# Attention with four heads' keys in separate 32-row tiles, and without filler matmuls

## The chip, the cores and the metric

The kernel runs on all 8 cores of one Trainium2 chip. Each core does the same program on its own data: it owns half of one sequence (512 of 1024 tokens), and the cores exchange nothing. The metric is the device time of the slowest core in microseconds. Engines are named as in the profile: PE is TensorE (PEld its weight loads), DVE is VectorE, ACT is ScalarE, POOL is GpSimd, and SP is the engine whose queue issues the DMAs.

## The reference

One layer in Macaron form, on x of shape (4, 1024, 128), all in float32:

```
x = x + 0.5 * ffn(layernorm(x))
x = x + attn(layernorm(x))
x = x + 0.5 * ffn(layernorm(x))

attn: q, k, v = x @ Wq + bq, x @ Wk + bk, x @ Wv + bv     16 heads of 8 columns
      q, k = rope(q), rope(k)
      p = softmax(q k^T / sqrt(8));  out = (p v) @ Wo + bo
ffn:  8 experts (128 -> 512 -> 128, gelu), every expert computed,
      summed with the top-2 gate weights
```

## The kernel before, in words

Three phases follow one another: `ffn_phase` over all 1024 tokens of the sequence, `attention_phase` for the core's 512 queries against 1024 keys, and `ffn_phase` again over the 512 own tokens. Between phases all engines meet. Inside a phase each engine runs its own list in program order, and semaphores tie them.

**How a head's scores are made.** A head has 8 dimensions. Queries and keys are kept as a high and a low part, so a head takes a slot of 32 rows: 8 dimensions by 4 rows (`ROWS`), three for the parts of the product (`PARTS`) and one for the maximum of each query, which is placed there as a negative column so that the matmul subtracts it. Four heads (`HG`) fill the 128 rows of a query tile. Before, a key tile also has 128 rows, but for one head only: `place_keys` writes the head's slot, and the 96 other rows are zero, so the tile of a half (512 keys) for four heads is 4 x 512 columns. All score and maximum matmuls are therefore 128 rows by 128 columns of weights with 512 moving columns. The key tiles are `kept.own_keys`, `key_more` and `kept.xn_keys`; they are filled with a slot pattern (`slot_rows`, by DVE and ACT) or with zeros and ones (POOL), and then 8-row DMAs place each head's part.

**Rounds.** Attention has four rounds g = 0 to 3 (`G`), each for four heads. A round has 16 positions p (`POS`): 8 key tiles k by two pairs of heads. At each position PE computes the scores of two heads (`score`, L1525), ACT takes the exponential (L1426; in round 3 both heads in one instruction, L1431), and after each second position PE sums the probabilities times the values (`sums`, L1537, four 32-column matmuls side by side). Beside the scores of round g stand the maxima of round g+1 (`maximum`, L1488), which DVE reads with a reduction (L1292): two halves of 512 keys for 16 pairs of head and query tile, 32 units a round, into `neg_max_part`. When all are there DVE joins the halves (`max_columns`, L1300), PE turns them (`turn_max`), and DVE adds them to the queries (`queries_with_max`, L1306), upon which the next round's scores can start. DVE also makes the denominators of the round before in four steps (`den`) and adds a projected result to x.

**The ring.** Seven PSUM banks (`RING`) are shared: 3 for scores and 4 for maxima of one bank each; the eighth is `o_ps` for the sums.

**The start of attention.** `start` lists what comes ahead of round 0: the last maxima of round 0's own half, the turn of the other half's normalised tokens, its key projection (L226), the values (L1454, L1457), and then the maxima of the other half (L1472), each 512 columns. Eight more maxima stand in the tail of the first ffn_phase (`own_maximum`, L1034), out of `OWN_FIRST`. POOL fills the value tiles meanwhile (L1248), while DVE normalises (`att_normalise`, L218).

**Fillers.** `keep_busy` (L251) issues matmuls whose result nobody reads. `BUSY` places them in `start` ahead of a unit, by number; `BUSY_DEN` places 13 between the last sums and the last output. The ffn_phase has its own (`BUSY_FFN`, `BUSY_LOGITS`, `BUSY_HIDDEN`).

## Time and profile before

| | us |
|---|---|
| median of 3 runs | 350.9 (349.96 to 351.15) |
| profiled execution, slowest core (core 4): span | 348.7 |
| spans of the 8 cores | 345.1 to 348.7 |
| PE, DVE, ACT, POOL busy | 311.0, 274.3, 198.7, 138.4 |
| mean granted clock of TensorE, core 4 | 0.934 |

The profiled execution's own time is its span of 348.7 us; the median of the timed runs is 2.2 us above it. Attention takes the stretch from about 147.5 to 286.6 us of the span: its start to 185.9, rounds 0 to 2 to 260.9, round 3 to 282. A timeline row gives start in us, duration in us, engine, line, operation, output<-inputs, shape and count, with idle time before it in brackets. A granted clock of 1.00 is 2.4 GHz, one of 0.50 is 1.2 GHz.

### The profile page before, as it was taken

The page shows a single profiled execution, that of the slowest core. Times are in us where ns is not written, and L with a number is a line of the kernel's source. Part 1 is how long each engine was busy: PE and PEld are TensorE (multiplying, and loading weights), DVE is VectorE, ACT ScalarE, POOL GpSimd, SP SyncE. Part 2 cuts the span into 40 slices and gives each one's busy share as a digit, 9 for nine tenths or more (in the row PEclk, how much of TensorE's full clock was granted, in tenths as well). Part 3 has the DMA queues.
Part 4 walks back from the last instruction along what each step waited for, and adds up shares of the span by engine and source line. Part 5 has one row for each costly group of instructions (what it writes and reads, how often), then busy time and mean ns, then how long its engine had stood idle before and what let it go on. Part 6 is the DMA issues. An engine that isn't in the chain of part 4 may idle for free. (4 is left out here: it accounts for less than half of the span.)

```text
span 348.7 us, 4009 instructions; the slowest of 8 cores (345.1 to 348.7 us)
## 1 busy us (share of the span) xinstructions
PE 311.0 (89%) x1363; PEld 210.7 (60%) x1363; DVE 274.3 (79%) x410; ACT 198.7 (57%) x290; POOL 138.4 (40%) x79
## 2 busy tenths in 40 slices
PE   5878799799978986879998999999998999999974
PEld 2655578578755864646784554554543366788852
DVE  2879998948999999784398998988962066799992
ACT  1655846588565752133204766666667924988760
POOL 2735859979695854080520000100101001254450
PEclk9668889999999995896599999999999999999998
DMA  5837001011230101010221101110000000111101
GB/s 151 250 94 167 30 0 39 0 23 53 46 59 18 37 18 36 2 24 11 33 37 26 32 2 21 24 25 0 0 3 0 2 0 0 65 30 50 40 2 30
DMA packets 12712, 12.93 MB, mean 37 GB/s; under 512 B 1867, under 2 KB 8580, under 8 KB 12564
## 3 DMA queue, kind: packets, MB, share of 16 engines
q1 hardware_dynamic: 12692, 12.68, 14.7%
q8 instruction: 11, 0.18, 0.2%
q14 instruction: 9, 0.07, 0.1%
...
## 5 line engine op out<-in xcount | busy, mean ns | idle before, releaser
L545 POOL TENSOR_TENSOR ffn_h_lo<-ffn_h,ffn_h_hi 128x1024 fp32r<-128x1024 f32 x36 | 97.1, 2714 | 61.7 <-ACT ffn_h_hi L814 61.3
L808 ACT ACTIVATE ffn_h<-ffn_h_ps,kept_b_col 128x512 f32<-128x512 f32 x96 | 61.9, 686 | 30.8 <-PE ffn_h_ps L99 30.7
L1426 ACT ACTIVATE kept_region<-attn_ring_ps 128x512 f32<-128x512 f32 x96 | 50.5, 605 | 40.2 <-PE attn_ring_ps L1525 39.9
L99 PE MATMUL ffn_h_ps<-kept_turned,kept_w_hi 128*128 128x512 f32 x192 | 68.5, 413 | 0.0
L1292 DVE TENSOR_REDUCE kept_neg_max_part<-attn_ring_ps 128x1 f32<-128x512 f32 x96 | 59.8, 680 | 7.9 <-PE attn_ring_ps L1488 7.8
L670 DVE TENSOR_TENSOR ffn_h<-ffn_h,kept_region 128x1024 f32<-128x1024 f32 x28 | 54.9, 1997 | 6.7 <-DMA kept_region<-combine_weights 6.0
L814 ACT ACTIVATE ffn_h_hi<-ffn_h 128x1024 fp32r<-128x1024 f32 x48 | 50.9, 1059 | 11.5 <-DVE ffn_h L670 11.3
L99 PE MATMUL ffn_y_ps<-ffn_h_hi,kept_w_hi 128*128 128x512 f32 x96 | 41.0, 428 | 12.2 <-POOL ffn_h_lo L545 7.7
L99 PEld LDWEIGHTS ffn_h_ps<-kept_turned,kept_w_hi 128*128 128x128 f32 x192 | 37.9, 198 | 9.0
L99 PE MATMUL ffn_y_ps<-ffn_h_lo,kept_w_hi 128*128 128x512 f32 x96 | 40.0, 417 | 0.0
L99 PE MATMUL ffn_y_ps<-ffn_h_hi,kept_w_lo 128*128 128x512 f32 x96 | 39.9, 416 | 0.0
L99 PE MATMUL ffn_h_ps<-kept_turned,kept_w_lo 128*128 128x512 f32 x96 | 39.3, 409 | 0.0
L1274 POOL TENSOR_TENSOR attn_head_sum<-attn_head_sum,attn_den_back 128x512 f32<-128x512 f32 x3 | 3.9, 1297 | 89.1 <-DVE attn_den_back L1325 89.1
L1537 PE MATMUL attn_o_ps<-kept_region,attn_value 128*32 128x512 f32 x256 | 34.1, 604 | 0.8 <-ACT attn_head_sum L1416 0.8
L99 PEld LDWEIGHTS ffn_y_ps<-ffn_h_hi,kept_w_hi 128*128 128x128 f32 x96 | 19.4, 202 | 21.6 <-POOL ffn_h_lo L545 11.7
L1525 PE MATMUL attn_ring_ps<-attn_query_max,attn_key 128*128 128x512 f32 x80 | 32.0, 428 | 0.2
L1525 PEld LDWEIGHTS attn_ring_ps<-attn_query_max,attn_key 128*128 128x128 f32 x80 | 14.6, 188 | 20.3 <-ACT kept_region L1426 12.3
L670 DVE TENSOR_TENSOR ffn_h<-ffn_h,ffn_c_ps 128x1024 f32<-128x1024 f32 x16 | 19.0, 1216 | 6.0 <-PE ffn_c_ps L928 5.0
L1282 DVE TENSOR_REDUCE kept_neg_max_part<-attn_ring_ps 128x1 f32<-128x512 f32 x24 | 14.9, 680 | 9.6 <-PE attn_ring_ps L1472 9.6
L99 PEld LDWEIGHTS ffn_y_ps<-ffn_h_lo,kept_w_hi 128*128 128x128 f32 x96 | 19.2, 200 | 4.7
L99 PEld LDWEIGHTS ffn_y_ps<-ffn_h_hi,kept_w_lo 128*128 128x128 f32 x96 | 19.3, 201 | 4.2
L99 PEld LDWEIGHTS ffn_h_ps<-kept_turned,kept_w_lo 128*128 128x128 f32 x96 | 19.1, 198 | 4.3
...
## 6 DMA issues: line engine op xcount, KB each, us to landing
...
```

What stands on the lines that cost most here:

```text
L99: ins = pe.matmul(out, lhs[a], rhs[b], start=start and n == 0, stop=stop and n == len(pairs) - 1)
L545: pool.tensor_tensor(h_lo[:, i % 2, c], h[:, i % H_RING, c], h_hi[:, i % 2, c].bitcast(F32), ALU.subtract).then_inc(lo_ready, 1)
L670: dve.tensor_tensor(h[:, s, c], h[:, s, c], c_of.unsqueeze(1).to_broadcast([P, UNIT, CH]), ALU.mult).then_inc(scaled, 1)
L808: act.activation(h[:, i % H_RING, c, :], h_ps[:, c, :], ACT.Gelu_apprx_tanh, bias=kept.b1_col[:, e * HC + c:e * HC + c + 1]).then_inc(gelu ...
L814: act.activation(h_hi[:, i % 2, unit(n)], h[:, i % H_RING, unit(n)], ACT.Copy).then_inc(hi_ready, 1)
L1274: pool.tensor_tensor(head_sum[:, s % 2, :], head_sum[:, s % 2, :], den_back[:, :], ALU.mult).then_inc(head_scaled, 1)
L1282: dve.tensor_reduce(neg_max_part[:, h, q, j:j + 1], start_bank(u), AX.X, ALU.max, negate=True).then_inc(start_drained(u), 1)
L1292: dve.tensor_reduce(neg_max_part[:, h, q, j:j + 1], a_bank(n), AX.X, ALU.max, negate=True).then_inc(a_drained, 1)
L1426: act.activation(prob[:, k % 2, pair * PAIR + n, :], s_bank(g * EXPS + PAIR * p + n), ACT.Exp, scale=SCALE).then_inc(exp_done, 1)
L1525: pe.matmul(out, keys[g % len(keys)][k // QT][:, pair * PAIR + n, k % QT * P:(k % QT + 1) * P], query_max[:, g % 2, :], start=True, stop=T ...
L1537: ins = pe.matmul(o_ps[j * SLOT:(j + 1) * SLOT, :], value[:, k, g * HG + j, :], prob[:, k % 2, j, :], start=k == 0, stop=k == KT - 1)
```

## The change

It makes these edits:

- The keys of four heads stand in one tile of 128 rows, each head in its own 32 rows (`first_key`, `key_others`, `key_rest`); the rows that no DMA writes are filled with ones by POOL. Scores and maxima are matmuls over 32 rows (`slot(j)`), with 128 weight columns and 512 moving columns as before.
- The DMAs of keys have 32 rows instead of 8: three a round, and six for round 0 (three of them in the first ffn_phase), instead of 12 to 24 a round.
- A unit of maxima is both halves: two matmuls into two neighbouring banks and one reduction over 1024 elements, straight into `neg_max`; 16 units a round. The maxima of round 0 stay single, but go by query tile first and head second (`own_unit`).
- The ring has 3 banks for scores and two double banks for maxima.
- A maximum matmul stands beside each score matmul, on a head of the other pair; POOL waits for the normalised tokens before it fills keys and values; the slot fills of DVE and ACT go.
- `BUSY` is empty and `BUSY_DEN` is 0. The fillers of the ffn_phase stay.

```diff
-BUSY = {("max", 0, OWN_FIRST): 5, ("turn_xn", 1): 7, ("project", 1): 3, ("turn_max",): 6}
-BUSY |= {("max", 0, n): 2 for n in range(13, 16)} | {("max", 1, n): 1 if n % 4 else 3 for n in range(16)}
-BUSY_DEN = 13
+BUSY = {}
+
+BUSY_DEN = 0
...
+def slot(j):
+    return slice(j * SLOT, (j + 1) * SLOT)
...
+def place_keys(sp, kept, out, g, columns, done, low_waited=None):
+
+    rows = slice(g * P // ROWS, (g + 1) * P // ROWS)
     for r, p in ((0, kept.high), (2, kept.high), (1, kept.low)):
         if p is kept.low and low_waited is not None:
             sp.wait_ge(*low_waited)
-        sp.dma_start(out[j * SLOT + r:(j + 1) * SLOT:ROWS, j, :].bitcast(F32),
-                     p[KEY][rows, part(h)].bitcast(F32)).then_inc(done, 16)
+        sp.dma_start(out[r::ROWS, :].bitcast(F32), p[KEY][rows, columns].bitcast(F32)).then_inc(done, 16)
+
+
+def own_unit(n):
+
+    return divmod(n, HG)
...
-                pe.matmul(own_bank(n), kept.first_query[:, q * P:(q + 1) * P], kept.own_keys[:, j, :],
+                pe.matmul(own_bank(n), kept.first_query[slot(j), q * P:(q + 1) * P], kept.first_key[slot(j), :],
                           start=True, stop=True).then_inc(own_max_filled, 1)
...
-        key_more = ph.sb("key", [P, 4, HG, OWN], F32R)
-        keys = [(kept.own_keys, key_more[:, 0]), (key_more[:, 1], key_more[:, 2]), (kept.xn_keys, key_more[:, 3])]
+        key_others = ph.sb("key_others", [P, OWN], F32R)
+        key_rest = ph.sb("key_rest", [P, G - 1, S], F32R)
...
-        UNITS = HG * QT * 2
+        UNITS = HG * QT
...
         def unit(u):
-            j, rest = divmod(u, 2 * QT)
-            return j, rest // 2, rest % 2
+            q, n = divmod(u, HG)
+            return (2, 0, 3, 1)[n], q
...
-        S_RING = RING // 2
-        A_RING = RING - S_RING
+        S_RING = 3
+        A_BANKS = RING - S_RING
+        A_RING = A_BANKS // 2
...
-                at_once = 3 - p % 2 if g == 0 and p < 12 else 2
+                at_once = 3 if g == 0 and p % 8 == 0 else 1
...
         def _(pool):
-            pool.memset(query[1][:, :].bitcast(F32), 0.0).then_inc(query_filled, 1)
+            pool.memset(query_more[:, :, :].bitcast(F32), 0.0).then_inc(query_filled, 1)
             att_root(pool, kept, 1)
+            pool.wait_ge(kept.xn_ready, 2 * QT)
+            pool.memset(key_others[:, :].bitcast(F32), 1.0).then_inc(others_filled, 1)
+            pool.memset(key_rest[:, :, :].bitcast(F32), 1.0).then_inc(key_filled, 1)
...
-                j, q, h = unit(u)
-                dve.tensor_reduce(neg_max_part[:, h, q, j:j + 1], a_bank(n), AX.X, ALU.max,
+                j, q = unit(u)
+                dve.tensor_reduce(neg_max[:, q, j:j + 1], a_banks(n), AX.XY, ALU.max,
                                   negate=True).then_inc(a_drained, 1)
...
-                pe.matmul(a_bank(n), query[t % 2][:, q * P:(q + 1) * P], keys[t % len(keys)][h][:, j, :],
-                          start=True, stop=True).then_inc(a_filled, 1)
+                j, q = unit(u)
+
+                if h == 0:
+                    wait(pe, a_drained, n - A_RING + 1)
+                if (u, h) == (0, 0):
+                    pe.wait_ge(query_placed[t], 16 * PARTS)
+                    pe.wait_ge(key_placed[t], 16 * PARTS)
+                ins = pe.matmul(a_banks(n)[:, h, :], query[t][slot(j), q * P:(q + 1) * P], key_half(t, h)[slot(j), :],
+                                start=True, stop=True)
+                if h == 1:
+                    ins.then_inc(a_filled, 1)
...
-                pe.matmul(out, keys[g % len(keys)][k // QT][:, pair * PAIR + n, k % QT * P:(k % QT + 1) * P], query_max[:, g % 2, :],
+                j = pair * PAIR + n
+                pe.matmul(out, key_half(g, k // QT)[slot(j), k % QT * P:(k % QT + 1) * P], query_max[slot(j), g % 2, :],
                           start=True, stop=True).then_inc(s_filled, 1)
...
+                    uses = a_uses[g][p][EARLY if (g, p) == (0, 0) else 0:]
+                    beside = uses[:1] if uses and uses[0][1] < UNITS else []
                     for n in range(PAIR):
                         score(g, p, n)
-                        if (g, p) != (0, 0) or n >= EARLY:
-                            take(g, p, n)
-                    for n in range(PAIR, len(a_uses[g][p])):
+                        for t, u in beside:
+                            maximum(t, u, n)
+                    for n in range(len(a_uses[g][p]) - len(uses) + len(beside), len(a_uses[g][p])):
                         take(g, p, n)
```

How the rows of three places move. First PE between the last start maxima and the first scores of round 0, before (L251 is a filler, L1472 a start maximum, L1488 a maximum of round 1, L1476 the turn, L1525 a score):

```order
L251 MATMUL attn_o_ps<-kept_w_hi 128x512
L1472 MATMUL attn_ring_ps<-attn_key,kept_first_query 128x512
L1488 MATMUL attn_ring_ps<-attn_key,attn_query 128x512 x2
L251 MATMUL attn_o_ps<-kept_w_hi 128x512 x6
L1476 MATMUL attn_ring_ps<-kept_cst,attn_max_cols 128x128 x4
L1525 MATMUL attn_ring_ps<-attn_query_max,kept_turned 128x512 x2
```

and after (L1439 is a start maximum, L1455 a maximum of round 1, L1443 the turn, L1496 a score):

```order
L1439 MATMUL attn_ring_ps<-kept_first_key,kept_first_query 128x512 x3
L1439 MATMUL attn_ring_ps<-attn_key_others,kept_first_query 128x512 x16
L1455 MATMUL attn_ring_ps<-attn_key_rest,attn_query 128x512 x4
L1443 MATMUL attn_ring_ps<-kept_cst,attn_max_cols 128x128 x4
L1496 MATMUL attn_ring_ps<-attn_query_max,kept_first_key 128x512
```

The 19 start maxima now follow one another with nothing between them, and four matmuls (two units of two) stand ahead of the turn instead of two.

Next PE in round 1, one tile of keys between two groups of head sums, before (L1537):

```order
L1537 MATMUL attn_o_ps<-kept_region,attn_value 32x512 x4
L1525 MATMUL attn_ring_ps<-attn_query_max,attn_key 128x512
L1488 MATMUL attn_ring_ps<-kept_turned,kept_first_query 128x512
L1525 MATMUL attn_ring_ps<-attn_query_max,attn_key 128x512
L1488 MATMUL attn_ring_ps<-attn_key,kept_first_query 128x512
```

and after (L1508 is the sums):

```order
L1508 MATMUL attn_o_ps<-kept_region,attn_value 32x512 x4
L1496 MATMUL attn_ring_ps<-attn_query_max,attn_key_rest 128x512
L1455 MATMUL attn_ring_ps<-attn_key_rest,attn_query 128x512
L1496 MATMUL attn_ring_ps<-attn_query_max,attn_key_rest 128x512
L1455 MATMUL attn_ring_ps<-attn_key_rest,attn_query 128x512
```

Both go on with the same two lines in turn until eight matmuls stand between the sums: the sequence in a round is the same, and what differs is the rows that each matmul covers. Last PE between the last sums and the second ffn_phase, before:

```order
L1537 MATMUL attn_o_ps<-kept_region,attn_value 32x512 x4
L251 MATMUL attn_ring_ps<-kept_w_hi 128x512 x13
L1548 MATMUL attn_ring_ps<-kept_wo,attn_head_sum 128x128 x4
L1059 UNCONDITIONAL_BRANCH
L860 UNCONDITIONAL_BRANCH
L879 MATMUL ffn_g_bank<-kept_bg_row,kept_ones_row 128x32
L251 MATMUL ffn_h_ps<-kept_w_hi 128x512 x12
L872 MATMUL ffn_t_ps<-kept_cst,kept_xn 128x128 x4
```

and after:

```order
L1508 MATMUL attn_o_ps<-kept_region,attn_value 32x512 x4
L1519 MATMUL attn_ring_ps<-kept_wo,attn_head_sum 128x128 x4
L1054 UNCONDITIONAL_BRANCH
L856 UNCONDITIONAL_BRANCH
L875 MATMUL ffn_g_bank<-kept_bg_row,kept_ones_row 128x32
L249 MATMUL ffn_h_ps<-kept_w_hi 128x512 x12
L868 MATMUL ffn_t_ps<-kept_cst,kept_xn 128x128 x4
```

The row with 13 fillers is gone, and the 12 of the second ffn_phase still stand ahead of its first turn.

## Rows read from the trace of the kernel before

**Rows 1.** The page's own line, its parts 1 and 2.
```profile
span 348.7 us, 4009 instructions; the slowest of 8 cores (345.1 to 348.7 us)
PE 311.0 (89%) x1363; PEld 210.7 (60%) x1363; DVE 274.3 (79%) x410; ACT 198.7 (57%) x290; POOL 138.4 (40%) x79
PEclk9668889999999995896599999999999999999998
```

**Rows 2.** Windows of core 4 in rounds 0 and 3 of attention; columns as in the header.
```profile
core 4: us, PE busy (x) PEld busy (x) DVE busy (x) ACT busy (x) POOL busy (x), PEclk, DMA share, GB/s
200.00:210.00 10.00, 10.00 (x57) 5.33 (x53) 9.54 (x19) 6.62 (x13) 0.00 (x0) 1.00 0.01 2
270.00:280.00 10.00, 10.00 (x59) 3.66 (x57) 0.00 (x0) 9.07 (x11) 0.00 (x0) 1.00 0.01 2
```

**Rows 3.** Timeline of PE: head sums in rounds 1 and 3.
```profile
216.07 1.07 PE L1537 MATMUL attn_o_ps<-kept_region,attn_value 128*32 128x512 f32 x8
219.13 1.07 PE L1537 MATMUL attn_o_ps<-kept_region,attn_value 128*32 128x512 f32 x8
...
270.55 1.07 PE L1537 MATMUL attn_o_ps<-kept_region,attn_value 128*32 128x512 f32 x8
272.67 1.06 PE L1537 MATMUL attn_o_ps<-kept_region,attn_value 128*32 128x512 f32 x8
```

**Rows 4.** Timeline of PE: four 512-column matmuls before attention.
```profile
139.62 1.91 PE L1034 MATMUL ffn_h_ps<-kept_turned,kept_first_query 128*128 128x512 f32 x4
```

**Rows 5.** Timeline of DVE: the maxima and what lies between them.
```profile
173.58 9.66 DVE L1282 TENSOR_REDUCE kept_neg_max_part<-attn_ring_ps 128x1 f32<-128x512 f32 x16 [0.50 <-PE attn_ring_ps L1472]
183.47 0.17 DVE L1300 TENSOR_TENSOR attn_neg_max<-kept_neg_max_part 128x16 f32<-128x16 f32 x1 [0.23 <-DVE kept_neg_max_part L1282]
...
186.93 7.86 DVE L1292 TENSOR_REDUCE kept_neg_max_part<-attn_ring_ps 128x1 f32<-128x512 f32 x13 [1.06 <-PE attn_ring_ps L1488]
226.34 0.67 DVE L1354 TENSOR_TENSOR kept_x_all<-kept_x_all,attn_ring_ps 128x512 f32<-128x512 f32 x1
260.21 0.69 DVE L1306 TENSOR_TENSOR attn_query_max<-attn_query,attn_ring_ps 128x512 fp32r<-128x512 f32 x1 [1.32 <-PE attn_ring_ps L1496]
```

**Rows 6.** Timeline of DVE: the two layernorm applications.
```profile
150.18 3.87 DVE L218 TENSOR_SCALAR kept_xn<-kept_x_all,kept_att_mean_var,kept_att_rstd 128x128 f32<-128x128 f32 x4 [0.26 <-POOL kept_att_rstd L211]
...
289.60 1.12 DVE L605 TENSOR_SCALAR kept_xn<-kept_x_all,ffn_mean_var,ffn_rstd 128x128 f32<-128x128 f32 x4 [1.21 <-POOL ffn_rstd L534]
```

**Rows 7.** Timeline of POOL beside the first of them.
```profile
150.09 1.81 POOL L1248 MEMSET attn_value<- 128x2048 f32 x1
```

**Rows 8.** Timeline of PE from the turn to the first scores.
```profile
155.45 3.56 PE L226 MATMUL attn_ring_ps<-kept_region 128*128 128x512 f32 x4
...
168.14 1.22 PE L251 MATMUL attn_o_ps<-kept_w_hi 128*128 128x512 f32 x2
169.16 0.63 PE L1472 MATMUL attn_ring_ps<-kept_turned,kept_first_query 128*128 128x512 f32 x1
171.72 0.63 PE L1472 MATMUL attn_ring_ps<-kept_turned,kept_first_query 128*128 128x512 f32 x1
...
185.93 0.73 PE L1525 MATMUL attn_ring_ps<-attn_query_max,kept_turned 128*128 128x512 f32 x2 [1.20 <-DVE attn_query_max L1306]
```

**Rows 9.** Windows of core 4 around the clock's steps.
```profile
161.00:162.00 1.00, 1.00 (x7) 0.76 (x6) 0.97 (x2) 0.00 (x0) 0.00 (x0) 1.00 0.04 6
163.00:164.00 1.00, 1.00 (x4) 0.70 (x4) 0.00 (x0) 0.61 (x1) 0.00 (x0) 0.50 0.13 25
175.00:176.00 1.00, 1.00 (x6) 0.79 (x5) 1.00 (x3) 0.00 (x0) 0.92 (x2) 1.00 0.35 49
```

**Rows 10.** Timeline of PE at attention's end and the second layer's start.
```profile
282.13 3.24 PE L251 MATMUL attn_ring_ps<-kept_w_hi 128*128 128x512 f32 x13
287.21 3.02 PE L251 MATMUL ffn_h_ps<-kept_w_hi 128*128 128x512 f32 x12
290.06 1.04 PE L872 MATMUL ffn_t_ps<-kept_cst,kept_xn 128*128 128x128 f32 x4
```

136 lines of the change are left out of this document (49 added, 87 removed).

## The prediction

> **What bounds the kernel now.** I read the page first. PE is busy 311.0 of 348.7 us, DVE 274.3, ACT 198.7, and the granted clock is near full except in the first slices and around slices 15 to 19 [rows 1]. Such shares are means over stages, so I took windows of the stage that changes. In round 0 PE is busy 10.00 of 10 us, DVE 9.54, ACT 6.62; in round 3 PE 10.00, ACT 9.07, DVE 0 [rows 2]. A modelled PE end can flatter it, so the timeline has to say whether PE really runs back to back. It does: the head sums come every 3.06 us in round 1 and every 2.12 us in round 3 [rows 3], and round 1 has four more matmuls in between (8 against 4). That makes 0.94 / 4 = 0.235 us for one 512-column matmul and 3.06 - 8 x 0.235 = 1.18 us for a group of sums (1.07 busy, 0.11 around it). PE sets the pace of rounds 0 to 2. They last from the first score at 185.93 [rows 8] to the end of the last addition to the queries at 260.21 + 0.69 = 260.90 [rows 5]: 75.0 us for 24 key tiles, 3.12 each.
>
> DVE is close behind. A reduction of 512 elements costs 9.66 / 16 = 0.604 us in a row [rows 5], so 96 of them are 58.0 us of those 75.
>
> The start is another regime. At 168 to 172 us the clock is at its lower level and the matmuls are issued back to back: two start maxima with two fillers between are 1.28 us apart, (171.72 - 169.16) / 2, for three matmuls each [rows 8], thus 0.427 us for one of 512 columns at 1.2 GHz. That is the price of the lower level: 0.427 against 0.235.
>
> **What the clock does, by rows.** At 161 to 162 us it is granted 1.00, at 163 to 164 it is 0.50, though PE is shown busy 1.00 in both; what ran up to there were the value products, short matmuls of 128 columns, partly with a single active row. At 175 to 176, with 512-column matmuls over 128 rows back to back, it is 1.00 [rows 9]. So a busy PE by the page is not the same as a PE that keeps its clock: few rows and few columns lost it. The change replaces 128-row matmuls by 32-row ones in the whole of attention and takes away the 128-row fillers that stand between them at the start. No row here shows a 32-row matmul, and this is the unknown on which the sign hangs.
>
> **The change part by part,** against the profiled span of 348.7 us.
>
> 1. Tail of the first ffn_phase: six own maxima on PE at the lower clock, 6 x 0.427 = 2.6 us, as four in 1.91 show [rows 4]. On different 32-row groups two can run at once: -1.3 at best, and the second product behind them may then meet a lower clock for longer. I take -0.8 (bounds -1.9 and 0).
>
> 2. Normalisation: DVE's four operations take 3.87 us beside POOL's fills, and the same four take 1.12 us in the second ffn_phase with POOL idle [rows 6]; the fills are 1.81 us each and lie in the same stretch [rows 7]. POOL now waits until the tokens are normalised, so DVE should need 1.12: -2.75, on the path, since the turn and the projection (L226) wait for it. The fills are now beside DVE's rotation of the keys, three operations with two SBUF inputs; I price that at 0 and bound it by one fill, +1.8. By the Trainium skill (page SBUF — State Buffer, section Who interferes with whom) a VectorE operation with two SBUF inputs is held only by a GpSimd operation that reads SBUF, which a fill does not; by that the bound would be 0, and no run here shows it yet.
>
> 3. Values: 4 tiles a half behind the projection. Before, part of it ran at 2.4 GHz. I take +0.8 for more of it at 1.2 (bounds 0 and +1.6).
>
> 4. Start maxima: the two fillers ahead of the first go (169.16 - 168.14 = -1.0), three units were PE's at 1.28 and become DVE's at 0.604 (3 x 0.68 = -2.0); the 16 after them already ran at DVE's pace, so their fillers were hidden and give nothing. Then DVE reads two double units ahead of the addition to the queries instead of two single ones. A double reduction: at most 2 x 0.604 = 1.21, if nothing is saved, and at least 1.21 - 0.17 = 1.04, if what a DVE operation on 16 elements takes [rows 5] is paid once instead of twice. I take 1.13: two of them less two single ones are +1.05.
> Parts 2 to 4: -2.75 + 0.8 - 1.0 - 2.0 + 1.05 = -3.9. The 6 fillers ahead of the turn were hidden by DVE's joins.
>
> 5. The keys' DMAs become fewer and larger, and SP waits less. The keys of the other half are needed some 7 us after they can be sent: 0, on either side.
>
> 6. Rounds 0 to 2. Four facts: 96 reductions become 48 of 1.13 = 54.2 us (-3.8 of DVE); a score and a maximum stand on different row groups; matmuls of one group still follow one another, so eight matmuls of a tile need at least four matmul times; the sums stay. With the clock low a tile costs PE 4 x 0.427 + 1.07 x 1.82 + 0.11 = 3.77 us, where 1.82 is 0.427 / 0.235. 24 tiles are 90.5 us against 75.0: +15.5. Why low: PE enters round 0 after some 30 us without the fillers, with the values and 32-row matmuls at DVE's pace, and in the round half of its time goes to 32-row matmuls. I take this case. With the clock high a tile is 4 x 0.235 + 1.18 = 2.12 of PE and 2 x 1.13 = 2.26 of DVE plus its other work (the additions of 0.67 and 0.69, the joins of 0.17 [rows 5], the denominators), which I put at some 8 us in three rounds: 62 us or more, and the lower end is about -10. The upper end has no overlap of row groups and a low clock: 8 x 0.427 + 2.06 = 5.5 a tile, 132 us, +57.
>
> 7. Round 3, 17 us at 2.12 a tile: no maxima. With the clock high ACT sets it, busy 9.07 of 10 [rows 2], -1.5; all at the lower clock a tile is 2 x 0.427 + 2.06 = 2.9 with overlap in pairs, +6.3 for eight tiles. The sums fill most of such a tile and nothing makes PE wait, so I expect the clock to come back in it: +1.
>
> 8. The end. The 13 fillers cover DVE's denominators; the last output started right at their end, so leaving them out gives 0.3 at most. But PE then does nearly nothing for 4 us, and the 12 fillers of the second ffn_phase, which stand ahead of the first turn and end there at 290.06 [rows 10], would run at 0.427: 5.1 instead of 2.9 us, +2.2. Together +1.9 (bounds -0.3, and +4 if the first hidden products are slow too).
>
> Sum: -0.8 - 3.9 + 15.5 + 1 + 1.9 = +13.7, a span of 362.4. The median of the runs lies 2.2 above the profiled span: 364.6, and I say 364, 13 above the 350.9 of before.
>
> **The rivals.**
>
> A. The clock comes up in round 0 and stays: PE is busy without pause there at the lower level, and if the clock goes with that as it did with 128-row matmuls, the stretch at 175 us speaks for it [rows 9]. Then part 6 is, with DVE's 62 us and some waiting on two double banks, about 66 us, -9, with +1.5 for a slow entry; part 7 is -1.5, parts 1 and 2 to 4 and 8 as above: -0.8 - 3.9 - 7.5 - 1.5 + 1.9 = -11.8, thus 339. Against it: the value products. This ends on the other side; it decides where the clock is 1.00 by the third key tile of round 0. The Trainium skill stands behind both halves of this case: TensorE: Matmul & The Clock Gate, Part 3 (Packing small matmuls — row/col tiling) gives 3.07 times for four row tiles of 512 columns, and its Part 1 (The HAM clock gate) says that activity releases the throttle; by these the time would be that of this rival, and no run here shows either for 32 rows yet.
>
> B. The row groups do not overlap and the clock is high: a tile stays at 8 x 0.235 + 1.18, part 6 is 0, and the rest is -3.9 + 1.9: 349. For it: two neighbours share the queue and wait on different semaphores, and the double banks are only two. This is the case in which the packing does nothing for time.
>
> C. No overlap and a low clock: +57 in part 6, 405. For it only that a low clock makes every wait worse.
>
> D. The clock swings within the rounds, about half the tiles at each level: (3.77 + 2.75) / 2 = 3.26 a tile, +3, with part 7 at 0: +0.2, and 351 in all.
>
> **Chances.** The forecast 0.55, A 0.25, D 0.08, B 0.07, C 0.05. Within 0.3% (1.1 us) of 350.9 is about what a measurement of this kernel can tell from no change. Faster: A, most of B and a part of D, 0.33. Same: 0.05. Slower: the forecast, C and the rest of D, 0.62. The range: the forecast's own is 355 to 374, by the clock coming up for some tiles below and by slow values and a slow entry of the second layer above; to leave out no more than 2 in 10 it must reach to A: 338 to 375.
>
> **What would show it.** Right: a granted clock of 0.50 in the windows of rounds 0 to 2, head sums some 3.8 us apart there, score matmuls of two row groups starting together, normalisation in 1.1 us, the first score 3 to 5 us earlier, and a clock of 0.50 around the last 12 fillers. Wrong: a clock of 1.00 after the first tiles of round 0, with sums 2.3 to 2.8 us apart; or score and maximum 0.235 or 0.427 us apart, one behind the other, which takes the overlap away; or a DVE reduction of 1024 elements above 1.21 us, which makes DVE the bound at any clock.

## The result and the profile after

The changed kernel takes 383.3 us (median of four runs, 382.57 to 383.75), against 350.6 (349.96 to 351.15) for the kernel before on the same chip: a ratio of 1.0937, with a 95% interval from 1.0915 to 1.0959. The forecast was 364, with a range up to 375. The sign was right, the size was less than half, and the time lies above the range. In what follows a time is the median of all runs of a kernel, while a ratio and its interval leave out the runs that fell in the chip's slower state, so the two need not match to the last digit.

The page of the changed kernel (the slowest core's own line, two of the busy sums, and the granted clock in 40 slices), beside [rows 1]:

```profile
span 381.2 us, 3730 instructions; the slowest of 8 cores (372.9 to 381.2 us)
...
PE 325.8 (85%) x1299; PEld 189.5 (50%) x1299; DVE 271.0 (71%) x358; ACT 192.9 (51%) x287; POOL 135.0 (35%) x72
...
PEclk9589899899999998655555555555555696999999
```

Its windows in rounds 0, 2 and 3, beside [rows 2]:

```profile
core 6: us, PE busy (x) PEld busy (x) DVE busy (x) ACT busy (x) POOL busy (x), PEclk, DMA share, GB/s
200.00:210.00 10.00, 8.98 (x35) 3.33 (x36) 6.88 (x8) 3.44 (x8) 0.00 (x0) 0.50 0.00 0
...
270.00:280.00 10.00, 9.80 (x40) 4.08 (x40) 5.13 (x5) 3.61 (x8) 0.25 (x1) 0.50 0.00 1
300.00:310.00 10.00, 8.58 (x68) 2.02 (x60) 0.00 (x0) 9.53 (x11) 0.30 (x1) 0.93 0.00 0
```

On this core the granted clock is at its lower level (0.50, 1.2 GHz) through all of rounds 0 to 2, with PE shown busy 9.0 to 9.8 of 10 us, where before the clock was 1.00. It comes back only in round 3. Six of the eight cores show the same. On the other two it rises inside the rounds for a while: on core 1 in round 2 (256.5 to 259.9 us, and from 277.0 on), and on core 2 around the end of round 1 (245.8 to 259.4 us):

```profile
core 2: us, PE busy (x) PEld busy (x) DVE busy (x) ACT busy (x) POOL busy (x), PEclk, DMA share, GB/s
250.00:259.00 9.00, 8.32 (x52) 3.21 (x52) 7.92 (x8) 6.35 (x13) 0.00 (x0) 1.00 0.00 0
```

Stage times in us, one profiled execution each. For every boundary the median over the eight cores is taken, and a stage is the difference of two such medians (start: from the last statistics to the first score; a round: to the end of the addition to the queries; end: from the last head sums). Where the cores differ, a row hides it; the text then names the cores.

| kernel | ffn 1 | start | round 0 | round 1 | round 2 | round 3 | end |
|---|---|---|---|---|---|---|---|
| before | 146.7 | 37.0 | 23.8 | 26.1 | 25.0 | 20.7 | 67.1 |
| after | 148.4 | 33.8 | 32.9 | 37.1 | 36.1 | 20.1 | 69.1 |
| tiles_fillers | 148.9 | 51.8 | 32.7 | 34.5 | 31.7 | 19.2 | 67.1 |
| before_no_fillers | 147.2 | 36.4 | 26.1 | 26.1 | 25.0 | 20.7 | 69.5 |
| full_rows | 148.8 | 34.1 | 28.0 | 27.7 | 26.1 | 20.3 | 68.2 |
| before_pool_waits | 145.8 | 33.9 | 23.8 | 26.1 | 25.0 | 20.7 | 67.0 |
| spread | 149.4 | 34.5 | 31.3 | 26.3 | 23.0 | 18.3 | 69.2 |
| spread_halved | 148.6 | 33.8 | 26.7 | 25.0 | 24.5 | 19.3 | 68.1 |

Rounds 0 to 2 are 106.1 us instead of 74.9. That is +31.2, while the median span grew by 30.9 in all; the other stages nearly cancel. Their time per key tile reads off PE's timeline in round 0, beside [rows 3] and [rows 8]:

```profile
188.06 1.94 PE L1508 MATMUL attn_o_ps<-kept_region,attn_value 128*32 128x512 f32 x8
189.92 0.79 PE L1496 MATMUL attn_ring_ps<-attn_query_max,kept_first_key 32*128 32x512 f32 x1
189.92 0.79 PE L1455 MATMUL attn_ring_ps<-attn_key_rest,attn_query 32*128 32x512 f32 x1
189.93 0.80 PE L1496 MATMUL attn_ring_ps<-attn_query_max,kept_first_key 32*128 32x512 f32 x2
190.52 0.63 PE L1455 MATMUL attn_ring_ps<-attn_key_rest,attn_query 32*128 32x512 f32 x2
191.46 0.79 PE L1496 MATMUL attn_ring_ps<-attn_query_max,kept_first_key 32*128 32x512 f32 x1 [0.31 <-ACT kept_region L1393]
191.46 0.79 PE L1455 MATMUL attn_ring_ps<-attn_key_rest,attn_query 32*128 32x512 f32 x1
192.18 1.08 PE L1508 MATMUL attn_o_ps<-kept_region,attn_value 128*32 128x512 f32 x4
```

ScalarE and VectorE in the same tile:

```profile
190.81 2.07 ACT L1393 ACTIVATE kept_region<-attn_ring_ps 128x512 f32<-128x512 f32 x4 [2.27 <-PE attn_ring_ps L1496]
...
191.18 2.37 DVE L1259 TENSOR_REDUCE attn_neg_max<-attn_ring_ps 128x1 f32<-128x1024 f32 x2 [1.79 <-PE attn_ring_ps L1455]
```

Groups of sums start at 188.06 and 192.18: 4.12 us a tile, and this repeats. Three things are to be seen. Matmuls of different row groups start together (189.92, 189.92, 189.93), so the overlap is real. Two maxima of one row group stand 0.59 us apart (189.92, 190.52). And the fourth score, at 191.46, waits for an exponential of line 1393, while ACT itself had been idle for 2.27 us and DVE for 1.79 us: neither of them is full, and the engines wait for each other in a ring.

### The profile page after: what moved, and what is told of

The parts are those of the page before. It is cut to its first block and busy times, and to the rows that moved or that the text cites. A ratio compares the mean times of both kernels' runs of the same rounds, so it can differ in the third digit from the quotient of the medians.

```text
span 381.2 us, 3730 instructions; the slowest of 8 cores (372.9 to 381.2 us)
## 1 busy us (share of the span) xinstructions
PE 325.8 (85%) x1299; PEld 189.5 (50%) x1299; DVE 271.0 (71%) x358; ACT 192.9 (51%) x287; POOL 135.0 (35%) x72
## 5 line engine op out<-in xcount | busy, mean ns | idle before, releaser
L1259 DVE TENSOR_REDUCE attn_neg_max<-attn_ring_ps 128x1 f32<-128x1024 f32 x48 | 57.1, 1222 | 36.0 <-PE attn_ring_ps L1455 36.0
L804 ACT ACTIVATE ffn_h<-ffn_h_ps,kept_b_col 128x512 f32<-128x512 f32 x96 | 62.1, 688 | 33.0 <-PE ffn_h_ps L99 32.9
L99 PE MATMUL ffn_h_ps<-kept_xn_t,kept_w_hi 128*128 128x512 f32 x192 | 69.2, 416 | 0.0
L1508 PE MATMUL attn_o_ps<-kept_region,attn_value 128*32 128x512 f32 x256 | 56.7, 976 | 2.8 <-ACT kept_region L1398 1.4
L1455 PE MATMUL attn_ring_ps<-attn_key_rest,attn_query 32*128 32x512 f32 x96 | 50.7, 705 | 2.0 <-DVE kept_neg_max_part L1249 1.0
L99 PEld LDWEIGHTS ffn_h_ps<-kept_xn_t,kept_w_hi 128*128 128x128 f32 x192 | 38.2, 199 | 9.0
L99 PE MATMUL ffn_h_ps<-kept_xn_t,kept_w_lo 128*128 128x512 f32 x96 | 39.6, 413 | 0.0
L1496 PEld LDWEIGHTS attn_ring_ps<-attn_query_max,attn_key_rest 32*128 32x128 f32 x96 | 14.6, 270 | 48.6 <-issue 25.8
L1496 PE MATMUL attn_ring_ps<-attn_query_max,attn_key_rest 32*128 32x512 f32 x96 | 36.1, 717 | 2.0 <-ACT kept_region L1393 2.0
L1455 PEld LDWEIGHTS attn_ring_ps<-attn_key_rest,attn_query 32*128 32x128 f32 x96 | 20.4, 305 | 5.3 <-DVE attn_neg_max L1259 2.8
L99 PEld LDWEIGHTS ffn_h_ps<-kept_xn_t,kept_w_lo 128*128 128x128 f32 x96 | 19.1, 199 | 4.3
(170 smaller groups left out, 390.2 us busy)
```

The source lines that it names most:

```text
L99: ins = pe.matmul(out, lhs[a], rhs[b], start=start and n == 0, stop=stop and n == len(pairs) - 1)
L804: act.activation(h[:, i % H_RING, c, :], h_ps[:, c, :], ACT.Gelu_apprx_tanh, bias=kept.b1_col[:, e * HC + c:e * HC + c + 1]).then_inc(gelu ...
L1259: dve.tensor_reduce(neg_max[:, q, j:j + 1], a_banks(n), AX.XY, ALU.max, negate=True).then_inc(a_drained, 1)
L1455: ins = pe.matmul(a_banks(n)[:, h, :], query[t][slot(j), q * P:(q + 1) * P], key_half(t, h)[slot(j), :], start=True, stop=True)
L1496: pe.matmul(out, key_half(g, k // QT)[slot(j), k % QT * P:(k % QT + 1) * P], query_max[slot(j), g % 2, :], start=True, stop=True).then_inc ...
L1508: ins = pe.matmul(o_ps[j * SLOT:(j + 1) * SLOT, :], value[:, k, g * HG + j, :], prob[:, k % 2, j, :], start=k == 0, stop=k == KT - 1)
```

## The experiments

The first three ask what lowers the clock; the fourth takes one line of the change alone. Their expectations set two theories against each other. Theory 1: the rows of the matmuls decide (32-row matmuls do not hold or raise the clock). Theory 2: the clock merely entered the rounds low, because the start's fillers had gone.

**tiles_fillers**: the changed kernel with all of attention's fillers as before.

```diff
-BUSY = {}
-BUSY_DEN = 0
+BUSY = {("max", 0, OWN_FIRST): 5, ("turn_xn", 1): 7, ("project", 1): 3, ("turn_max",): 6}
+BUSY |= {("max", 0, n): 2 for n in range(13, 16)} | {("max", 1, n): 1 if n % 4 else 3 for n in range(16)}
+BUSY_DEN = 13
```

> The changed kernel with the attention fillers of before put back (start and denominators). Theory 1, the 32-row matmuls of the rounds cannot keep the clock up: the clock is at 2.4 GHz when round 0 begins and falls to 1.2 within its first tiles, sums again some 4.1 us apart, 376 to 384 us. Theory 2, the rounds are slow only because they are entered at 1.2 GHz: the clock stays at 1.00 through rounds 0 to 2, sums 2.3 to 2.8 us apart, 338 to 346 us.

Measured: 398.9 us (two runs, 398.15 and 399.67), 15.6 more than without the fillers and above both forecasts, because the start is 18 us longer. Four of the eight cores (0, 2, 3 and 7) entered round 0 at 1.00 and were back at 0.50 within 2.0 us; the other four entered at 0.50. On the slowest core (7) rounds 0 to 2 then stay at 0.50; on six of the others the clock rises for single stretches in rounds 1 and 2, more than in the changed kernel, and those rounds are shorter there. So missing fillers are not what holds the clock down on the slowest core. PE in the start, on that core:

```profile
172.89 0.79 PE L1439 MATMUL attn_ring_ps<-attn_key_others,kept_first_query 32*128 32x512 f32 x1
173.61 0.80 PE L249 MATMUL attn_o_ps<-kept_w_hi 128*128 128x512 f32 x1
174.34 0.79 PE L1439 MATMUL attn_ring_ps<-attn_key_others,kept_first_query 32*128 32x512 f32 x1
```

Filler and maximum alternate at 0.72 us each, above VectorE's 0.604 [rows 5], so the fillers, 36 between 165 and 201 us, are on the path: that is the longer start.

**before_no_fillers**: the kernel before, `BUSY = {}` and `BUSY_DEN = 0`.

> The kernel before without the attention fillers, nothing else changed. Theory 1: the 128-row matmuls of round 0 raise the clock by themselves after one or two key tiles of about 5.4 us; the loss is 2 to 6 us, 352 to 357 us. Theory 2: the rounds keep the clock they are entered with, 1.2 GHz, a tile is 8 x 0.427 + 2 = 5.4 us throughout, 400 us or more.

Measured: 353.3 us, ratio 1.0085 (1.0049 to 1.0120). Round 0 is 2.3 us longer and the end 2.4; rounds 1 and 2 are as before. All eight cores enter round 0 at 0.50, and the clock rises 2.9 to 6.1 us after the first score: the 128-row rounds bring it up themselves. All fillers of attention together are worth 2.7 us there.

**full_rows**: the changed kernel, each score and maximum reading all 128 rows (the values are then other ones).

```diff
-                pe.matmul(out, key_half(g, k // QT)[slot(j), k % QT * P:(k % QT + 1) * P], query_max[slot(j), g % 2, :],
+                pe.matmul(out, key_half(g, k // QT)[:, k % QT * P:(k % QT + 1) * P], query_max[:, g % 2, :],
```

> The changed kernel in its order, DMAs, ring and reductions, but every score and maximum matmul reads all 128 rows of the same tiles instead of 32 (so the scores are sums over four heads); no fillers. Theory 1: the clock is at 1.00 from the second or third tile of round 0 and a tile is 8 x 0.235 + 1.18 = 3.1 us, 350 to 358 us, faster than the changed kernel though nothing can overlap. Theory 2: the clock stays at 1.2 GHz, 5.4 us a tile, 410 us or more. A third, that the double banks and the double reductions cost the time: tiles stay above 4 us with the clock at 1.00.

Measured: 358.1 us (two runs), ratio 1.0226 (1.0148 to 1.0304), 25 less than the changed kernel. Two of its matmuls in round 1:

```profile
224.49 0.39 PE L1455 MATMUL attn_ring_ps<-attn_key_rest,attn_query 128*128 128x512 f32 x1
224.72 0.39 PE L1496 MATMUL attn_ring_ps<-attn_query_max,attn_key_rest 128*128 128x512 f32 x1
```

The same matmuls in the same order, one behind the other 0.23 us apart at 2.4 GHz, are faster than four side by side at 1.2. With order, waits and buffers unchanged, the rows that each matmul reads account for 25 of the 33 us and for the clock of the rounds. The values differ too, but the kernel before, whose 96 other rows are zeros, holds 1.00 as well [rows 2], which makes the values an unlikely reason. The other 8 us are not of the rows: this kernel is still slower than the one before. Its rounds are 4.2, 1.6 and 1.1 us longer. The entry without fillers costs 2.3 us in before_no_fillers; that the two double banks cost the rest was not tested.

**before_pool_waits**: the kernel before, and GpSimd starts its fills only when the tokens are normalised (the change's one-line wait alone).

```diff
             att_root(pool, kept, 1)
+            pool.wait_ge(kept.xn_ready, 2 * QT)
```

> The kernel before with one line of the change: POOL waits for the normalised tokens before its fills. If DVE's four normalisations are held by the fills, they take 1.12 instead of 3.87 us, and with the turn behind them on the path the time is 2.5 to 3 us shorter, 347.5 to 348. If POOL's later fills or the clock then take it back: 350 to 351.

Measured: 345.3 us, ratio 0.987 (0.9813 to 0.9927); the start is 3.1 us shorter by the table, and the rounds and the end do not move. It beats both kernels, and the forecast of 347.5 to 348 too. Counted on each core from the last aggregation of the statistics to the first score, it is 32.8 us on most cores, against 37.0 before. Of these 4.2 us the normalisation is 2.75; for the rest no cause was shown. Its normalisation, beside [rows 6]:

```profile
148.46 1.12 DVE L218 TENSOR_SCALAR kept_xn<-kept_x_all,kept_att_mean_var,kept_att_rstd 128x128 f32<-128x128 f32 x4 [0.26 <-POOL kept_att_rstd L211]
```

The next four ask what made the tile 4.12 us instead of the forecast's 3.77, and how much 128-row work brings the clock back.

**spread**: a double unit holds the same half of the keys for two heads, not both halves for one head, so that the four matmuls of a position use four row groups. Two small joins a round come back.

```diff
-            return (2, 0, 3, 1)[n], q
+            return PAIR * (1 - n % 2), q, n // 2
...
-                ins = pe.matmul(a_banks(n)[:, h, :], query[t][slot(j), q * P:(q + 1) * P], key_half(t, h)[slot(j), :],
+                ins = pe.matmul(a_banks(n)[:, i, :], query[t][slot(j + i), q * P:(q + 1) * P], key_half(t, h)[slot(j + i), :],
```

> The changed kernel with its maxima dealt out otherwise: one double unit holds the same half of the keys for two neighbouring heads instead of both halves for one head, so the four matmuls of a position (score, maximum, score, maximum) read four different row groups, where before the two maxima of a position read one group. The reduction keeps its size (128x1024 elements, two results instead of one), and the two halves are joined by one small operation more a round. Theory 1: in rounds 0 to 2 TensorE is the bound at 1.2 GHz, and what made a key tile 4.12 us instead of the 3.77 that I forecast is that two matmuls of the same row group cannot overlap and stand 0.585 us apart. Then the eight matmuls of a key tile take about two pairs' time, 1.2 us instead of 2.26, the tile falls to 3.0 to 3.3 us (there the exponentials bound it, as in the kernel before), rounds 0 to 2 fall from 106 to 80 to 88 us, and the time from 383.3 to 357 to 366. Theory 2: each matmul costs TensorE about 0.28 us of its own whatever its rows, or the double reduction of 1.2 us on VectorE is the bound; then the tile stays at 4.0 to 4.1 and the time at 380 to 384.

Measured: 372.7 us (365.56 to 375.47), no interval since its cores fall apart: in the profiled execution their spans are 349.7 to 370.4. Seven have the clock at 0.50 for the first 29 us of round 0 and more, with tiles of 4.12 and 4.13 us, exactly as before the edit (core 7 has one short stretch at 1.00 in it). On core 1:

```profile
203.62 0.79 PE L1493 MATMUL attn_ring_ps<-attn_query_max,attn_key_others 32*128 32x512 f32 x1
203.62 0.79 PE L1452 MATMUL attn_ring_ps<-attn_key_rest,attn_query 32*128 32x512 f32 x1
203.62 0.79 PE L1493 MATMUL attn_ring_ps<-attn_query_max,attn_key_others 32*128 32x512 f32 x1
203.62 1.21 PE L1452 MATMUL attn_ring_ps<-attn_key_rest,attn_query 32*128 32x512 f32 x2
...
205.15 0.79 PE L1493 MATMUL attn_ring_ps<-attn_query_max,attn_key_others 32*128 32x512 f32 x1 [0.32 <-ACT kept_region L1390]
205.16 0.79 PE L1452 MATMUL attn_ring_ps<-attn_key_rest,attn_query 32*128 32x512 f32 x1
205.88 1.94 PE L1505 MATMUL attn_o_ps<-kept_region,attn_value 128*32 128x512 f32 x8
```

The four matmuls now start together (203.62), and it gains nothing. My theory that the crowded row group is the bound of this tile is refuted. What ends the tile is the score at 205.15, which waits for its bank: 1.53 us from the first score to that release, 0.73 for the pair, 1.86 for the sums, 4.12. On five of the eight cores (1, 2, 5, 6 and 7) the clock rises around the end of round 0 or in round 1 and is at 1.00 through round 2. On the first four of them rounds 1 and 2 take some 24.6 and 23.0 us, less than before's 26.1 and 25.0. On the other three (0, 3 and 4) it rises and falls again.

**spread_den**: the same, with `BUSY_DEN = 13`.

> The same as the kernel with the maxima dealt out over four row groups, and the 13 filler matmuls ahead of the last output put back. If what the change lost at its end is the lower clock in the next feed-forward layer, this is 1.5 to 2.5 us less than that kernel. If the layer's own fillers bring the clock up at once, there is no difference, or 0.5 us more.

Measured: 371.8 us (368.67 to 372.13), the same spread of cores; the end alone is 67.1 instead of 69.2 us. That is the 1.5 to 2.5 us that I expected, in the stage where I expected it: the end's +2 is the missing 13 fillers.

**max_full_rows**: the changed kernel with maxima of 128 rows in rounds 0 to 2, scores of 32.

> The changed kernel, but in rounds 0 to 2 the maxima read all 128 rows (their values are then not the reference's maxima), the scores still 32. Half of the matmuls of a key tile are then of 128 rows. If the rows that a matmul uses decide the clock and half of them is enough, rounds 0 to 2 run at 2.4 GHz, a tile is 3.05 to 3.2 us, and the time is 356 to 362, as with all matmuls of 128 rows (358). If half is not enough, the clock stays at 1.2 GHz, the four maxima do not overlap anything and a tile is 8 x 0.6 to 0.72 + 1.9 = 6.7 to 7.7 us, so the time is 383 + 24 x 2.6 to 3.5 = 445 to 467. A clock that changes inside the rounds gives a time between.

Measured: 455.9 us, ratio 1.2973 (1.2913 to 1.3034). A window of its slowest core, columns as above, and PE's timeline:

```profile
240.00:250.00 10.00, 10.00 (x26) 3.89 (x30) 3.10 (x4) 2.99 (x5) 0.00 (x0) 0.50 0.00 0
```

```profile
205.30 0.79 PE L1496 MATMUL attn_ring_ps<-attn_query_max,kept_first_key 32*128 32x512 f32 x1
206.03 0.80 PE L1455 MATMUL attn_ring_ps<-attn_key_rest,attn_query 128*128 128x512 f32 x1
```

On this core the clock stays at 0.50 from before round 0 until the last 12 us of round 2, though PE is shown busy without a break (five other cores had 13.7 us at 1.00 late in round 1), and the shapes alternate at 0.72 us each, against 0.427 for matmuls of one shape at this level [rows 8]: each change of shape costs 0.3. Eight of 0.72 and the sums of 1.86 are the 7.6 us a tile, within what I expected for the case that half of the matmuls is not enough.

**round_fillers**: one 128-row filler ahead of each pair of scores in rounds 0 to 2.

> The changed kernel with one filler matmul of 128 rows and 512 columns ahead of each pair of scores in rounds 0 to 2, two for each key tile. If two of them are enough to bring the clock to 2.4 GHz, they cost TensorE 0.43 us a tile at that clock, which hides beside the exponentials, and the time is 354 to 362. If not, each costs 0.43 to 0.8 us at 1.2 GHz on the bound, 24 x 0.86 to 1.6 = 21 to 38 us more: 404 to 421.

Measured: 387.5 us, ratio 1.1073 (1.1030 to 1.1117). It lies between my two cases. The rounds are 42.5, 39.5 and 27.2 us: the clock does rise for good on every core, but only in the course of round 1, and until then the fillers cost 0.73 us each on the path.

The next four take up the chain of the score banks: three banks for the scores, four scores a tile.

**sums_between**: in rounds 0 to 2 the sums of a tile stand ahead of the last score of the next tile.

```diff
                     for n in range(PAIR):
+                        if k >= 1 and pair == PAIRS - 1 and n == PAIR - 1 and g < G - 1:
+                            sums(g, k - 1)
                         score(g, p, n)
```

> The changed kernel with one move: in rounds 0 to 2 the sums of a key tile stand ahead of the last score of the next tile instead of behind it. In the changed kernel a key tile of 4.12 us reads as a chain: the first score of a tile ends, its exponential ends and frees one of the three score banks 1.54 us after that score began, only then the fourth score can start (0.72), and the sums (1.86) come behind it: 1.54 + 0.72 + 1.86 = 4.12. Theory 3 (this chain is the bound at 1.2 GHz): with the sums in the gap that the exponential leaves, the chain goes, and what is left is TensorE's own work, three steps of 0.59 for the matmuls of one row group that cannot overlap, the sums and one last step, 3.6 to 3.8 us a tile: 24 x 0.3 to 0.5 = 8 to 12 us less, 371 to 376. Theory 1 (matmuls of one row group that cannot overlap are the bound): the same 4.1 and 381 to 385.

Measured: 380.7 us, ratio 1.0764 (1.0721 to 1.0807), and tiles of 4.73 us at the lower level in rounds 0 and 1 (36.4 and 38.3). The tile is slower, where I expected 3.6 to 3.8. The kernel as a whole is no slower than the changed one, since on seven of eight cores the clock is at 1.00 through most of round 2 (25.2 us). **spread_between** is the same edit on the spread kernel.

> The kernel with the maxima dealt out over four row groups, with the same move of the sums. Its tile is 4.12 us at 1.2 GHz as well, which speaks for the chain (theory 3). If the chain is the bound, the tile is 2 x 0.59 + 1.86 = 3.05 us at 1.2 GHz, and 2.4 to 2.6 at 2.4 GHz, where the exponentials and the double reductions are next (4 x 0.52 and 2 x 1.14). The time is then 352 to 360 where the clock stays low, and 338 to 345 where it rises in round 0. If something else holds the tile (a fixed cost of each matmul), it stays at 365 to 375.

Measured: 386.9 us, ratio 1.0927 (1.0896 to 1.0958), where I expected 352 to 360; the tile is 4.73 as well, and on the slowest core, shown here, the clock stays at 0.50 through rounds 0 to 2:

```profile
211.84 0.79 PE L1493 MATMUL attn_ring_ps<-attn_query_max,attn_key_others 32*128 32x512 f32 x1
...
213.31 0.79 PE L1493 MATMUL attn_ring_ps<-attn_query_max,attn_key_others 32*128 32x512 f32 x1 [0.26 <-ACT kept_region L1390]
213.98 0.79 PE L1452 MATMUL attn_ring_ps<-attn_key_rest,attn_query 32*128 32x512 f32 x1
214.70 1.94 PE L1505 MATMUL attn_o_ps<-kept_region,attn_value 128*32 128x512 f32 x8
```

I had read the chain rightly and moved it wrongly. Wherever the sums stand, four scores lie between two groups of them, and the fourth waits for the exponential of the first. Now the first is the one behind the sums (211.84), its release comes 1.47 later (213.31), and one matmul more (0.67) stands behind the waiting one: 1.47 + 0.67 + 0.72 + 1.86 = 4.72. The sum closes in all three orders, at 4.12 with crowded and with spread row groups, and at 4.73, and the trace names the exponential as what the fourth score waits for. This is a reading of traces, made after two forecasts from the same chain had missed. No run takes the chain away and leaves the rest as it is; a fourth bank for scores would have been that test.

**spread_between_fillers**: the same, with 128-row fillers in groups in the start and at the end.

> The same, and fillers of 128 rows in groups where TensorE waits for VectorE in the start: four ahead of every fourth maximum, eight ahead of the turn of the maxima, and the 13 ahead of the last output. Switching between a filler and a maximum of 32 rows cost 0.72 us for each of them where they alternated; in groups it is paid once in four. If they bring the clock to 2.4 GHz before round 0 and the rounds then keep it, the time is 333 to 341; if the clock falls back in the rounds, the fillers only add their own time at 1.2 GHz, 3 to 8 us, to that of the kernel without them.

Measured: 390.2 us, ratio 1.1064 (1.0978 to 1.1149). All eight cores entered round 0 at 1.00, were back at 0.50 within 2.3 us of the first score, and stayed there up to the last 7 us of round 2. In those first microseconds PE also had waits (busy 1.78 of 3.00 us from 187.5 to 190.5 on the slowest core). So entering high does not help; that the 32 rows alone brought the clock down is not shown by it.

**before_between**: the moved sums on before_pool_waits.

> The kernel before, with GpSimd's wait for the normalisation (345.3 us) and the same move of the sums. At 2.4 GHz its tile is 3.05 us, of which the matmuls are 8 x 0.22 + 0.99 = 2.7; if the rest of 0.3 is the same wait for a score bank, 24 x 0.2 to 0.4 = 5 to 9 us go: 336 to 341. If ScalarE or VectorE bound the tile (four reductions of 0.66 and the other work), nothing goes: 344 to 346.

Measured: 345.6 us, ratio 0.9853 (0.9823 to 0.9882), no more than before_pool_waits had (345.3), and not the 336 to 341 of a chain. At 2.4 GHz and 128 rows PE itself fills the tile: in the kernel before, from 217.07 to 220.12 us, six steps of 0.23 between matmuls, 0.34 and 0.33 for the matmul behind the sums and the one ahead of them, and sums of 0.99 make 3.05.

The last six kernels put the sums in two halves, two heads behind each pair of scores, which leaves no more than two scores between sums.

**halved**, on the changed kernel:

```diff
-                    if k >= 1 and pair == PAIRS - 1:
+                    if k >= 1 and g < G - 1:
+                        sums(g, k - 1, range(pair * PAIR, (pair + 1) * PAIR))
+                    elif k >= 1 and pair == PAIRS - 1:
                         sums(g, k - 1)
```

> The changed kernel, with the sums of a key tile in rounds 0 to 2 in two halves: two heads behind the first pair of scores of the next tile, two behind the second. No more than two scores then follow each other without sums between, so a score's bank has been freed by its exponential. If the chain (first score, exponential, fourth score, sums) is what makes the tile 4.12 us, it is broken, but the two maxima of one row group follow each other in each position: 0.59 + 0.6 to 0.7 for the matmuls and 0.94 for two heads' sums, twice, 4.3 to 4.5 us, a little more than now: 384 to 392. If the matmuls only cost what TensorE's own work comes to, whatever the chain, 4.1 and 382 to 385.

**spread_halved**, on the spread kernel:

> The same with the maxima dealt out over four row groups. Each position is one step of four matmuls side by side (0.72 at 1.2 GHz) and two heads' sums (0.94): 3.3 us a tile, 24 x 0.8 = 19 us less than with 4.12: 360 to 366 if the clock stays low, and, if it rises in round 0, 2.4 to 2.6 us a tile and 335 to 348. If the row groups' overlap and the chain are not what bounds the tile, it stays at 4.1 and 365 to 375 or above.

Measured: 377.7 us for halved, ratio 1.0795 (1.0756 to 1.0834), below both cases of its forecast, and 350.8 for spread_halved, ratio 1.0020 (0.9991 to 1.0050), between its two cases and equal to the kernel before. PE in the latter around the step of its clock:

```profile
191.12 1.92 PE L1505 MATMUL attn_o_ps<-kept_region,attn_value 128*32 128x512 f32 x4
192.97 0.79 PE L1493 MATMUL attn_ring_ps<-attn_query_max,kept_first_key 32*128 32x512 f32 x1
...
193.70 1.11 PE L1505 MATMUL attn_o_ps<-kept_region,attn_value 128*32 128x512 f32 x4
194.73 0.50 PE L1493 MATMUL attn_ring_ps<-attn_query_max,kept_first_key 32*128 32x512 f32 x1
...
195.16 1.05 PE L1505 MATMUL attn_o_ps<-kept_region,attn_value 128*32 128x512 f32 x4
```

A window of that core after it:

```profile
200.00:210.00 10.00, 9.07 (x51) 2.26 (x52) 9.50 (x12) 6.12 (x13) 0.00 (x0) 1.00 0.00 0
```

The sums of two heads take 1.85 us (191.12 to 192.97), as long as those of four did (188.06 to 189.92 above): the four heads' columns had run side by side, as four sums that start within 0.02 us of each other show. So at this level the halves double the sums' time. That is where my 3.3 us a tile was wrong; it is 5.16, two halves of 2.58, and no wait for an exponential is left. And then, with more work on PE for the same result, the clock rises after 6.0 to 9.4 us of round 0 on all eight cores (8.4 on core 1, shown here) and stays up through round 2: 2.83 us a tile from there. With crowded row groups a half takes 3.00 instead of 2.58 us, so here, without the wait for an exponential, crowding does cost 0.42, and the clock rises only around the start of round 1, after a round 0 of 44.1 us.

**spread_halved_fillers**, with the grouped fillers in the start and at the end:

> The same with fillers in groups in the start (four ahead of every fourth maximum, eight ahead of the turn) and the 13 ahead of the last output; with the longer tile the clock came into round 0 near 2.4 GHz and fell at once. If the denser tile keeps it, the time is 328 to 338. If it falls again, 3 us more than without them, less 2 at the end.

Measured: 352.8 us, ratio 1.0064 (1.0038 to 1.0089): the start pays 3.6 us for them, round 0 gains 0.8, the end 1.0.

Are the rounds safe at 2.4 GHz once they have it? **halved_round_0** has halves in round 0 alone and the 13 fillers at the end; **halved_round_0_turn** adds seven fillers around the turn of the maxima; **halved_tiles_1_4** has besides the halves in four tiles only.

> The kernel with the maxima over four row groups, and the sums in halves in round 0 only (350.8 us with halves in rounds 0 to 2), with the 13 fillers ahead of the last output. If a round of 32-row matmuls keeps 2.4 GHz once it has it, rounds 1 and 2 have tiles of 2.66 instead of 2.83 us: 25.0 and 24.5 fall to 24.6 and 23.0, round 3 as it is or a little less, the end 1 to 2 less: 345 to 348. If the clock falls in round 1 with whole sums, rounds 1 and 2 go to 33 to 35 each: 362 to 370.

> The same with seven fillers of 128 rows where TensorE waits around the turn of the maxima (three ahead of it, four behind it). They are 3.0 us of work at 1.2 GHz beside 2.9 us of idle time. If they bring the clock up by the first tile, round 0 is 24 to 25 us instead of 26.7 and the time 343 to 346; if not, it is 0 to 1 us above the kernel without them.

> The same with the halves in the first four tiles of sums only. If the clock is up by then and 32-row rounds keep it, 0 to 1 us less than the one with halves in all of round 0: 342 to 346. If it isn't up on every core by then, or falls, 350 to 372, with cores apart by some 20 us.

Measured: 366.9 us, ratio 1.0470 (1.0401 to 1.0538); 367.3 us (365.34 to 367.69); 360.5 us, ratio 1.0281 (1.0251 to 1.0311). All three missed their best case for one reason, seen in the cores of one execution of halved_round_0:

```profile
core 0: 363.5 us, clock 0.828
...
core 2: 341.2 us, clock 0.903
...
core 4: 339.9 us, clock 0.912
...
core 7: 364.2 us, clock 0.828
```

All cores run the same instructions and have 2.4 GHz at the end of round 0. With whole sums in round 1 some keep it (core 2: rounds 1 and 2 in 23.9 and 23.0 us) and some lose it (core 0: 32.5 and 33.1). The kernel ends with its slowest core. What goes with it is when the clock had risen. In the profiled executions of halved_round_0 and halved_round_0_turn, the eight cores on which it rose 5.7 to 6.1 us after the first score kept it through round 2, and the eight on which it rose after 8.6 to 9.3 us lost it again in round 1. Why this matters is not shown, and in halved_tiles_1_4 cores that had it early lost it too. With halves throughout, all eight keep it in the profiled execution, and ten runs lie within 348.56 to 352.75. So with whole sums, 32-row rounds keep the clock on some cores and not on others. The cores that keep it span 339.9 to 342.7 us, against 345.1 to 348.7 before [rows 1], and none of the orders tried keeps it on all of them at that price.

## Why the prediction was wrong, point by point

The forecast was the right case of the five, and its step on the clock held: 0.50 through rounds 0 to 2 on six of eight cores, the slowest among them. Rivals A, B and D fell with that, and C with the overlap that the timeline shows. Of the two reasons given for the low clock, the 32-row matmuls held (full_rows). The low entry does not carry it: before_no_fillers entered at 0.50 too and rose within 6.1 us. The step that failed is part 6, mis-sized: +15.5 forecast, +31.2 measured.

Part 6, first term, the tile: 3.77 forecast, 4.12 measured, 24 x 0.35 = 8.4 us. I priced the tile as TensorE's work alone. Its sums were 1.86 us (2.06 forecast) and the eight matmuls 2.26 (1.71). By the traces PE was no longer the bound; the ring of three score banks was. In it the exponentials, 0.60 us each in both kernels, stand between two pieces of matmul time that grew with the lower clock. The ring of three existed before, and should have warned me. Second term: tiles with a turn or an output, which I counted as any other, took 5.55 and 6.4 to 6.7 us. By the slowest core the rounds were 106.6 us, so 106.6 - 24 x 4.12 = 7.7 us lie there, against 75.0 - 24 x 3.06 = 1.6 before. The forecast set 24 bare tiles against a 75.0 that contains these 1.6, a slip of its own. 8.4 and 7.7 are the 16 that were missing. Why the tiles with a turn or an output grew so much was not tested. The upper bound in the text had no overlap and a low clock; my own case's range had room neither for a wait on a bank nor for longer tiles at a turn, and that is why 383 lies outside.

The double reduction, 1.13 forecast: two take 2.35 to 2.37 us, 1.18 each. Near enough, and DVE at 5 to 7 of 10 us was never the bound.

Part 1: -0.8 forecast, +1.7 measured. The own maxima do overlap, but the products behind them start at the lower clock. PE of the changed kernel there, and at the end:

```profile
141.97 0.80 PE L1029 MATMUL ffn_h_ps<-kept_first_key,kept_first_query 32*128 32x512 f32 x4
...
143.12 0.79 PE L99 MATMUL ffn_y_ps<-ffn_h_hi,kept_w_hi 128*128 128x512 f32 x1
143.71 0.63 PE L99 MATMUL ffn_y_ps<-ffn_h_hi,kept_w_lo 128*128 128x512 f32 x1
144.14 0.56 PE L99 MATMUL ffn_y_ps<-ffn_h_lo,kept_w_hi 128*128 128x512 f32 x1
...
318.62 4.57 PE L249 MATMUL ffn_h_ps<-kept_w_hi 128*128 128x512 f32 x12
```

These three cost some 0.7 us more than at 2.4 GHz (0.23 apart a few lines later in the same trace). The rest of the +1.7 was not settled; every kernel on the changed schedule shows it (148.4 to 149.8 against 145.3 to 147.2). The last line is for part 8.

VectorE and GpSimd of the changed kernel in the start:

```profile
152.08 1.12 DVE L216 TENSOR_SCALAR kept_xn<-kept_x_all,kept_att_mean_var,kept_att_rstd 128x128 f32<-128x128 f32 x4 [0.53 <-POOL kept_att_rstd L209]
...
160.17 0.69 DVE L241 TENSOR_TENSOR kept_region<-kept_low_k,kept_region 128x512 f32<-128x512 f32 x1
160.89 1.69 DVE L243 TENSOR_TENSOR kept_low_k<-kept_region,kept_high_k 128x512 fp32r<-128x512 f32 x1
...
160.76 1.27 POOL L1236 TENSOR_TENSOR kept_x_all<-kept_x_all,kept_b_o 128x512 f32<-128x512 f32 x1
```

Part 2: the normalisation takes 1.12 us (152.08), as forecast. The price of 0 for the rotation beside the fills: 0.69 us each while POOL fills (160.17), right. But the last one took 1.69 beside POOL's addition of two operands (160.76), a neighbour that I had not named. The Trainium skill (SBUF — State Buffer, Who interferes with whom) says that such an operation of VectorE is held by a GpSimd operation that reads SBUF and not by a fill; the trace agrees with both halves.

Parts 2 to 4: -3.9 forecast, -3.2 measured (37.0 to 33.8); before_pool_waits has 3.1 of it from the wait alone, so the values and the start maxima came out even, and not at the -1.15 left. Counted core by core from the last aggregation, it is 37.0 to 32.5 us on most cores, -4.5, of which the wait alone has 4.2; the two counts differ because cores 1 and 3 of the kernel before have 33.9.

Part 7, +1 forecast, -0.6 by the table. Behind that stand two groups: on four cores, the slowest among them, round 3, up to the end of the last sums, is 1.4 to 1.5 us longer than before's 21.3, as the clock rises only some 11.7 us into it (core 6, 0.93 in 300 to 310), and on the other four 1.4 to 1.8 us shorter. Once it is up, four scores start side by side.

Part 8: +1.9 forecast, +2.0 measured, and spread_den gives the 2.1 back with the 13 fillers. The 12 fillers that I named take 4.57 us instead of 3.02 [rows 10] (318.62).

On rival A the Trainium skill (TensorE: Matmul & The Clock Gate) was named for both halves. Part 3 of that page of the Trainium skill (Packing small matmuls — row/col tiling) has four row tiles run together, which is seen here: four start at 203.62 in spread. Part 1 of the same page of the Trainium skill (The HAM clock gate) says that activity releases the throttle. That is seen in the 128-row rounds of before_no_fillers and in the halves, and not in the changed kernel's rounds, where on six cores PE is shown busy 9 to 10 us of 10 for over 100 us at 0.50.
